# One program block for attention and experts, with seven shared batches ahead of the experts

### What is the reference?

```python
h = tokens_of_the_image_by_ssm(x)                    # 8 batches x 256 tokens x 256
h = concatenate([h, txt], axis=1)                    # 8 x 384 x 256
h = h + attention_layer(layernorm(h))                # retention, layernorm, W1 (1024) gelu W2, layernorm
z = layernorm(h).reshape(3072, 256)
scores = softmax(z @ gate_w.T)                       # 8 experts
topk_w, topk_idx = top_k(scores, 2)                  # normalised; rows over an expert's capacity (960) are dropped
y  = sum over the token's two experts of topk_w * (silu(z @ we_gate.T) * (z @ we_up.T)) @ we_down.T     # width 256
sh = (silu(z @ ws_gate.T) * (z @ ws_up.T)) @ ws_down.T                                                  # width 512
return h + (y + sh)
```

### What was edited?

The attention phase and the expert phase become functions that build their part of each engine's program inside one block. They share the PSUM banks by name. The expert phase hands the attention phase single steps (`Jobs`), which the attention code calls between its own last steps. The shared weights get buffers of their own, split in two parts during the last batch's feed-forward. Seven shared batches instead of five run before the experts. In shared batches the rounded copy `a_hi` is made on ScalarE (`a_high`) and no longer on VectorE. The router's `choose` is cut in four parts with shared-layer steps between them. All scatters are issued by the expert phase's program on GpSimd. Several SBUF tiles change order.

```diff
-SCATTERED_FIRST = 2
-SH_FIRST = 5
+SH_FIRST = 7
+IN_DRAIN = 4
...
 # attention, gpsimd
-            pool.wait_ge(routed, 1)
-            for b in range(SCATTERED_FIRST):
-                pool.wait_ge(z_rows, b + 1)
-                scatter(G, xs, ring, rt["slot_in"], b, scat)
...
 # attention, vector
             dve.wait_ge(masks_made, NE + 3)
-            choose()
-            g_low(B - 1, 3, 4, 5, 6, 7)
+            shares()
+            g_low(B - 1, 3)
+            best(0)
+            g_low(B - 1, 4, 5)
+            best(1)
+            g_low(B - 1, 6)
+            weights()
+            g_low(B - 1, 7)
+            jobs.shared_low(0)
+            jobs.x_low(0)
             residual(B - 1, 0)
-            place(0)
-            place(1)
-            dve.sem_inc(routed, 1)
+            jobs.shared_low(1)
             residual(B - 1, 1)
             stats_2(B - 1)
             chain_b(B + 1, LOW)
+            jobs.gated(0, 0)
+            place(0)
+            jobs.gated(0, 1)
+            jobs.a_low(0, 0)
+            place(1)
+            dve.sem_inc(routed, 1)
+            jobs.x_low(1)
+            jobs.gated(0, 2)
+            jobs.a_low(0, 1)
             scaled(B - 2)
             new_h(B - 2)
...
             chain_a(B, slice(LOW.start, HIGH.stop))
             keep_z(B - 2, B, LOW)
             keep_z(B - 1, B, HIGH)
-            dve.wait_ge(sh_high, 1)
-            V.tensor_tensor(sh_w[1][:], raw[:, 0:W_SH], sh_w[0][:].bitcast(F32), ALU.subtract)
+            jobs.gated(1, 2)
...
+            jobs.a_low(2, 0)
+            dve.wait_ge(lg_kept, B)
+            jobs.route_and_go_on()
 # attention, scalar
-            gelu_of(B - 1, 2, 3, 4, 5, 6, 7)
+            gelu_of(B - 1, 2, 3, 4)
+            act.wait_ge(next_loaded, 32)
+            jobs.shared_high(0)
+            gelu_of(B - 1, 5, 6, 7)
+            jobs.x_high(0)
+            jobs.shared_high(1)
             act.wait_ge(homes_made, 4)
             act.wait_ge(counted, 1)
-            for b in range(ROUTED_FIRST):
-                z_staging(b)
+            z_staging(0)
+            z_staging(1)
             n2_rows(B - 1)
...
 # attention, tensor
             pe.wait_ge(counted, 1)
-            places(T, psF[:, 0, :], rt, 0, ROUTED_FIRST * TB).then_inc(prefix, 1)
-            down(B - 1, 1, *range(FB))
+            places(T, psX[:, 1, :], rt, 0, ROUTED_FIRST * TB).then_inc(prefix, 1)
             turn_rows(B - 1, n2_ready, B - 1)
-            logits(B - 3)
+            logits(B - 3, psX[:, 0, :])
+            pe.wait_ge(gelu, B * (2 * FB))
+            for j in range(SB):
+                jobs.hidden(0, j)
+            jobs.hidden(1, 0)
+            jobs.hidden(1, 1)
+            pe.wait_ge(n2_ready, B)
+            jobs.down(0)
+            jobs.hidden(1, 2)
+            jobs.hidden(1, 3)
             turn_z(B - 2, psX)
-            turn_z(B - 1, psY)
-            logits(B - 2, 1)
-            logits(B - 1, 0, 1)
+            jobs.hidden(2, 0)
+            turn_z(B - 1, psX)
+            jobs.hidden(2, 1)
+            pe.wait_ge(z_copied, B)
+            logits(B - 2, psX[:, 0, :])
+            logits(B - 1, psX[:, 1, :])
+            jobs.route_and_go_on(lg_kept)
 # experts, vector
+            def gated_s(b, j):
+                blk = block_s(b) + j
+                par = blk % 2
+                dve.wait_ge(silu_ready, blk + 1)
+                if blk >= 2:
+                    dve.wait_ge(alo_ready, blk - 1)
+                V.tensor_tensor(act_a[par][:, 0:SEQ], silu_g[par][:, 0:SEQ], psGU[:, 2 * par + 1, 0:SEQ], ALU.mult).then_inc(a_ready, 1)
+
+            def a_low_s(b, j):
+                blk = block_s(b) + j
+                at = a_at(blk, SEQ)
+                dve.wait_ge(ahi_ready, blk + 1)
+                V.tensor_tensor(a_lo[:, at], act_a[blk % 2][:, 0:SEQ], a_hi[:, at].bitcast(F32), ALU.subtract).then_inc(alo_ready, 1)
...
+            def route_and_go_on():
+                scores()
+                gated_s(2, 2)
+                a_low_s(2, 1)
+                shares()
+                gated_s(2, 3)
+                a_low_s(2, 2)
+                best(0)
+                a_low_s(2, 3)
+                x_low_s(3)
+                gated_s(3, 0)
+                best(1)
+                gated_s(3, 1)
+                a_low_s(3, 0)
+                weights()
+                add(1)
+                gated_s(3, 2)
+                a_low_s(3, 1)
+                place(0)
+                gated_s(3, 3)
+                a_low_s(3, 2)
+                place(1)
+                dve.sem_inc(routed, 1)
+                a_low_s(3, 3)
+                x_low_s(IN_DRAIN)
+                add(IN_DRAIN - 2)
+                for b in range(IN_DRAIN, SH_FIRST):
+                    blocks(b, lambda j: x_low_s(b + 1) if j == 1 and b + 1 < SH_FIRST else None)
+                    if b == IN_DRAIN:
+                        expert_weights(0, 0)
+                    add(b - 1)
+                x_low_e(0, 0)
+                add(SH_FIRST - 1)
+                dve.wait_ge(alo_ready, SB * SH_FIRST)
+                units(dve, step)
+                last_batches()
...
+            def last_batches():
+                done = 0
+                for b in range(SH_FIRST, B):
+                    if b + 1 < B:
+                        x_low_s(b + 1)
+                    blocks(b, lambda j: None)
+                    if b > SH_FIRST:
+                        add(b - 1)
+                        combine(done)
+                        done += 1
+                for b in range(done, B - 1):
+                    combine(b)
+                add(B - 1)
+                combine(B - 1)
 # experts, scalar
+            def a_high_s(b, j):
+                blk = block_s(b) + j
+                act.wait_ge(a_ready, blk + 1)
+                A.activation(a_hi[:, a_at(blk, SEQ)], act_a[blk % 2][:, 0:SEQ], ACT.Copy).then_inc(ahi_ready, 1)
```

More of the change, by code:

```diff
@@ L1 @@
 from contextlib import ExitStack
+from dataclasses import dataclass
+from typing import Callable
 import math
@@ L425, in ln_chain, with attention @@
     assert k[0] == seen + LINKS
-def attn_phase(nc, io, scratch, per, xs):
+def attention(nc, io, scratch, per, xs, sem, ps):
     H, zT, ident, gate_w = per["H"], per["zT"], per["ident"], per["gate_w"]
@@ L459, in attn_phase @@
         g = [sb(f"g{j}", [P, SEQ]) for j in range(NG)]
-        sh_w = per["sh_w"]
-        g_hi, g_lo = (w[:].rearrange("p (f s) -> p f s", f=FB) for w in sh_w)
+        g_hi = sb("g_hi", [P, FB, SEQ], FR)
+        g_lo = sb("g_lo", [P, FB, SEQ], FR)
+        w2 = [sb(f"w2_{j}", [P, FB, D], FR) for j in range(2)]
+        w1 = [sb(f"w1_{j}", [P, DC, F_ATT], FR) for j in range(2)]
+        h1T.append(sb("h1T1", [P, DC, SEQ]))
+        h1n = sb("h1n", [P, TB, D])
         r2T = sb("r2T", [P, DC, SEQ])
@@ L515, in chains_b, with sync @@
             return LINKS * (j + 2)
-        @block.sync
-        def _(sp):
+        def sync(sp):
             for b in range(B):
@@ L650, in link @@
                 dve.wait_ge(route_step, links[0])
-            scores, choose, place = router(V, dve, link, rt, 0, ROUTED_FIRST * TB, psF[:, 0, :], r_exp, counted, prefix)
+            scores, shares, best, weights, place = router(V, dve, link, rt, 0, ROUTED_FIRST * TB, psX[:, 1, :], r_exp, counted, prefix)
             def step(j):
@@ L734, in _, with scalar @@
             keep_z(B - 1, B, HIGH)
-            dve.wait_ge(sh_high, 1)
-            V.tensor_tensor(sh_w[1][:], raw[:, 0:W_SH], sh_w[0][:].bitcast(F32), ALU.subtract)
-        @block.scalar
-        def _(act):
+            jobs.gated(1, 2)
+            jobs.a_low(1, 1)
+            jobs.x_low(2)
+            jobs.gated(1, 3)
+            jobs.a_low(1, 2)
+            jobs.add(0)
+            jobs.gated(2, 0)
+            jobs.a_low(1, 3)
+            jobs.gated(2, 1)
+            jobs.a_low(2, 0)
+            dve.wait_ge(lg_kept, B)
+            jobs.route_and_go_on()
+        def scalar(act, jobs):
             act.dma_start(cols[:, 0:4, :], io["cols"]).then_inc(consts[2], 16)
@@ L797, in z_of @@
                 act.wait_ge(ln_a, chains_a(j))
-                if t >= 1:
+                if t >= 1 and t < B - 1:
                     act.wait_ge(z_turned, t)
                 for i in range(TB):
-                    a = normalise(zn[:, i, :], Ht(t, i), 0, slots.start + i)
+                    a = normalise(zn_of(t)[:, i, :], Ht(t, i), 0, slots.start + i)
                 a.then_inc(z_ready, 1)
@@ L824, in step @@
                 if j >= 4:
-                    logits(j - 4)
+                    logits(j - 4, psG[:, 0, :])
                 if tail:
@@ L962, in turn_z, with logits @@
                     pe.wait_ge(r_ready, t + 3)
-                to_features(zn, ps).then_inc(z_turned, 1)
-            def logits(b, bank=0, o=0):
+                else:
+                    pe.wait_ge(z_copied, t)
+                    pe.wait_ge(lg_kept, B - 2)
+                    pe.wait_ge(routed, 1)
```

(219 more changed lines are left out.)

172 lines of the change are left out of this document (87 added, 85 removed).

### Where does the old version spend its time?

How to read it: one execution, slowest core, us unless ns; L and a number is a source line. 1 busy time by engine, 2 the same in 40 slices (tenths; PEclk the granted TensorE clock), 3 DMA queues, 4 the chain that set the end, 5 groups by cost and what they waited for, 6 DMA issues and landing times. The chain is left out here.

```text
span 641.9 us, 11825 instructions
## 1 busy us (share of the span) xinstructions
PE 491.9 (77%) x4596; PEld 465.6 (73%) x4596; DVE 447.5 (70%) x1137; ACT 284.5 (44%) x503; POOL 147.7 (23%) x169
## 2 busy tenths in 40 slices
PE   0033551459999999999771878999999999999974
PEld 0033440359999999999671878999998888898974
DVE  4999853665988978977758466655665565564895
ACT  1512113536788678777755551212344434343210
POOL 1000002000000000000017477300265555566000
PEclk9999999999999999999995578999999999999996
DMA  5997225305011123010002222453244456421762
GB/s 140 419 418 253 58 53 157 50 12 161 10 17 26 12 15 26 8 18 1 1 18 87 102 104 97 120 118 67 79 100 120 134 153 159 111 57 44 310 212 75
DMA packets 39194, 66.13 MB, mean 103 GB/s; under 512 B 13940, under 2 KB 30968, under 8 KB 38888
## 3 DMA queue, kind: packets, MB, share of 16 engines
q1 hardware_dynamic: 29496, 49.29, 24.6%
q0 software_dynamic: 8576, 16.01, 10.6%
q10 hardware_dynamic: 1072, 0.15, 0.1%
HBM read 32.69 MB, written 34.44 MB: 105 GB/s over the span
## 5 line engine op out<-in xcount | busy, mean ns | idle before, releaser
L1314 POOL DMA_INDIRECT expert_out<-y_out,out_row x64 | 73.6, 1149 | 95.4 <-ACT y_out L1472 80.4
L1450 ACT ACTIVATE silu_g<-psGU 128x384 f32<-128x384 f32 (+1 forms) x64 | 33.9, 532 | 108.6 <-PE psGU L1521 108.6
L370 PE MATMUL psK<-pw_re,l 64*32 64x64 f32 x896 | 26.5, 309 | 63.9 <-DVE pw_im L317 38.5
L1156 POOL DMA_INDIRECT expert_rows<-ring,slot_in x48 | 53.1, 1106 | 85.3 <-ACT ring L1148 62.7
L1333 DVE TENSOR_TENSOR act_a<-silu_g,psGU 128x384 f32<-128x384 f32 (+1 forms) x64 | 38.6, 603 | 40.8 <-ACT silu_g L1450 40.6
L370 PEld LDWEIGHTS psK<-pw_re,l 64*32 64x32 f32 x896 | 18.1, 140 | 66.5 <-issue 66.5
L1519 PE MATMUL psGU<-job_x_hi,sh_w 128*128 128x384 f32 x128 | 46.8, 366 | 9.0 <-DVE act_a L1333 6.5
L1519 PE MATMUL psGU<-job_x_hi,ex_w 128*128 128x480 f32 x128 | 49.9, 390 | 0.0
L897 PE MATMUL psF<-h_hi,w 128*128 128x384 f32 x128 | 45.3, 354 | 4.9 <-DVE w L597 4.6
L1521 PE MATMUL psGU<-job_x_hi,ex_w 128*128 128x480 f32 x128 | 48.9, 382 | 0.0
L897 PE MATMUL psG<-sh_w,w 128*128 128x384 f32 x128 | 45.9, 359 | 3.7 <-DVE sh_w L602 3.7
(11 more groups left out here) (230 smaller groups left out, 1459.8 us busy)
## 6 DMA issues: line engine op xcount, KB each, us to landing
expert_rows<-H SPq DMA_DIRECT2D x10, 816.0 KB, 19.2
xin<-expert_rows SPq DMA_DIRECT2D x8, 1020.0 KB, 7.5
raw<-in_ex_w SPq DMA_DIRECT2D x8, 768.0 KB, 9.3
expert_out<-H SPq DMA_DIRECT2D x7, 816.0 KB, 22.2
H<-in_ln_bias POOLq DMA_DIRECT2D x8, 384.0 KB, 7.4
out<-H SPq DMA_DIRECT2D x8, 384.0 KB, 2.6
raw<-in_raw_w SPq DMA_DIRECT2D x1, 2304.0 KB, 11.0
raw<-expert_out SPq DMA_DIRECT2D x3, 768.0 KB, 9.9
```

Of the source, the lines that this page charges most:

```text
L370: mm = pe.matmul(psK[32 * j:32 * j + 32, half, k % 4, g * NB:(g + 1) * NB], l4[o][r, slot, col].rearrange("p c a -> p (c a)"), (pw_re, pw_ ...
L1156: G.indirect_dma_start(out=xs[:, :], out_offset=bass.IndirectOffsetOnAxis(ap=slot_in[:, k, b * TB + t:b * TB + t + 1], axis=0), in_=z_stag ...
L1314: G.indirect_dma_start(out=eo[:, :], out_offset=bass.IndirectOffsetOnAxis(ap=out_row[:, e, h * XT + t:h * XT + t + 1], axis=0), in_=y_out[ ...
```

### What were the times without the change?

| | us |
|---|---|
| median of 3 runs | 643.68 (642.51 to 643.98) |
| the profiled execution, its own time | 643.94 |
| its span in the profile | 641.9 |
| PE busy (4596 matmuls) | 491.9 (77%) |
| DVE busy | 447.5 (70%) |
| ACT busy | 284.5 (44%) |
| POOL busy | 147.7 (23%) |

### What happened to the run time?

The kernel now needs 1.4% less time.

The changed kernel takes 634.4 us (median of 4 runs, 632.2 to 636.1) against 643.1 us (median of 4 runs, 639.7 to 644.0); the ratio is 0.986, 95% interval 0.982 to 0.990. It is faster by 8.7 us.

What follows compares the result with a forecast made beforehand. The prediction held that no engine is busy throughout where the change acts, with TensorE setting the pace later. Its sum was 643.7 - 15.0 (end) + 2.7 (experts' start) = 631.4 us; it predicted 631 us, between 621 and 640.

Steps and rivals of the forecast that it cites:

- the tail becomes VectorE's chain of eight combines and saves 15.0 us: Kernel end: eight combines of 2.59, one add of 0.95, then 2.9 us; end at 626.9 instead of 641.9, saving 15.0 us.
- 37 us were lost between attention and experts, and about 14 would stay: From attention matmuls' end to first expert matmul: 99.7 us held 63 us of batches; seven need 88, about 14 us loss stays.
- the first expert would start 2.7 us later: Start of the experts: seven batches ahead put it at 437.4 us instead of 434.7, or 2.7 us later.
- TensorE would set this start, with the rows close behind: Before the experts: batches on TensorE give 437.4 us; scatters bind nearly as hard, may end near 425, rows arrive near 435.
- the experts' stage itself would not change: Experts' stage, between the experts' start and the tail: the forecast sum gave it no term.
- The rival: Second routing delayed by VectorE's order: last scatter at 440 instead of 408, experts near 452, about 646 us; slower given 0.07.

### Why was the prediction right?

The direction and the main mechanism held. What set the start of the experts was not what the forecast had, and two terms were small by 2 us each. The main cause of the gain, stated outright: two shared batches, 12.6 us each on TensorE, left the tail, where they held up the end, and fitted into formerly idle time between attention and experts. The time from the last expert copy to the end fell from 54.2 to 38.6 us, while the first expert came only 4.5 us later. Neither half does it alone. With the drain filled but only five batches ahead the kernel took 646.8 us against 643.8; with seven batches ahead and no filled drain it took 653.0 us.

- That the tail becomes VectorE's chain of eight combines and saves 15.0 us: it saved 15.6. Moving the two batches does all of it: in the kernel before with nothing changed but seven batches ahead instead of five, the tail was 38.3 us. In the changed kernel, five or seven ahead differed by 13.3 us in the tail (51.9 against 38.6), and by 13.4 and 13.6 us in two variants of it. With five ahead the tail was already 2.3 us shorter than before; that part may come from the rounding copy made on ScalarE, which was not tried by itself, but with seven ahead nothing of it is left. The forecast took the chain to start where it did before, 14.6 us after the last expert copy. It started 13.4 us after it, and its second combine then waited 0.8 us for its rows.
- That 37 us were lost between attention and experts, and about 14 would stay: the forecast counted from 335 us, where the big attention matmuls had ended. TensorE was through its queue, all but the last shared product, at 435.5. That is 100.5 us for 88 us of batches, so 12.5 us were lost. The 14 was named by its parts but not added up from them, and part of its closeness is luck. Shared matmuls started at 331.9 us and not near 340.
- That the first expert would start 2.7 us later: it was 4.5. The step that was wrong is that TensorE would set this start, with the rows close behind. TensorE was free 0.8 us later than before, and then waited 3.7 us for the rows. The forecast had the last scatter end near 425 us and the rows on chip at 435; the last one started at 428.9, and the rows came at 439.2. The scatters were late because the second routing, cut up by shared work on VectorE, began 10.8 us later and lasted 24.9 us instead of 14.6. In the kernel before, the rows had been on chip 15.7 us before TensorE came to them; the scatters' slip of 20.8 us used that up. With that routing in one piece and five batches ahead, the routing ended 5.3 us earlier, the last scatter and the first expert came 5.5 and 5.6 us earlier and the kernel took 640.1 us instead of 646.8; with seven ahead it took 630.9 us instead of 634.4, which by itself is not clear of the noise. Most of the later start comes from VectorE too: ScalarE's last layernorm, which the routing needs, waited for VectorE's statistics and started at 356.5 us instead of 347.2. No run moved that start back.
- That the experts' stage itself would not change: it had no term in the sum and took 2.4 us more (155.4 instead of 153.0 us from its first matmul to its last copy). In the four kernels in which TensorE stood waiting for the first rows it took 155.3 to 156.6 us, in the four in which it did not 153.0 to 153.7. A TensorE that restarts at the lower clock (0.83 granted from 440 to 450 us, against 1.00 in the kernel before) is a likely reason for part of it; no run separates the parts.
- The rival, that VectorE's fixed order would delay the second routing, the last scatter slip to 440 us and the kernel take 646, named the right mechanism and too high a price: the scatter slipped by 20.8 us, not by 32, and the two more batches in TensorE's queue covered all but 3.7 us of it. With five batches ahead, where nothing covered the slip, TensorE waited 25.8 us for the rows.

The sum as measured on the spans: -0.3 up to 300 us, +4.8 more until the first expert, +2.4 in the experts' stage, -15.6 behind it: -8.7 us. The forecast sum was -12.3 us. The difference of 3.6 us is 1.8 at the first expert and 2.4 in the experts' stage, less 0.6 in the tail.

### What carries over to other kernels?

Filling the idle stretch was worth nothing by itself here (646.8 against 643.8 us): the work has to come from a place where it holds up the end, and the stage behind the stretch must not be waiting for something else. Before filling a gap, find what the next stage waits for last; here that was a chain of scatters fed by a routing on VectorE, and the filler stood in the way of the very chain that the gap had covered. Put the links of that chain first, and the filler behind them, as long as the engine that does the filling is not the next to bind.

### What did the runs show of the hardware?

- An indirect scatter (a DMA whose target rows are read from a table) of 128 rows of 272 floats mostly held GpSimd for 0.98 us, and 0.30 us passed before the next. The last 24 of them took 33 us in the kernel before and 33.7 in the changed one. This sequence set when the experts' rows were complete, while the DMA engines were busy only 27 to 29% of the time. The last one's data took 2.43 us from its start to landing. The Trainium skill, "DMA: Bandwidth & Descriptors", section "Anatomy of one DMA — SWDGE (gpsimd) path", gives 2.0 us plus the bytes over 436 GB/s, which as an estimate is 2.3 us for the 139 KB of one scatter; the trace agrees within about 0.1 us.
- The granted clock in the state-space stage (75 to 145 us) differed between executions, 0.98 in the kernel before and 0.55 in the changed one. At 300 us the two were within 0.3 us of each other, so the low clock cost nothing there; TensorE was busy for 30 of these 70 us. Two executions of the kernel before with mean clocks of 0.890 and 0.943 took 643.7 and 643.8 us.
- With 12 of the last 24 scatters left out of the changed kernel, the last one started only 8.4 us earlier, not half of 33: the wait was then ended by ScalarE, which stages the rows, 8.5 us in one piece.
